# Moving VectorE's value subtraction and the row setup of batches 1 to 3 in a fused attention and expert kernel

**Trace summary.** The page is one execution under the profiler, slowest core; times in us unless marked ns, Lnnn a source line. Parts: engine busy times, 40 slices in busy tenths (PEclk is TensorE's granted clock), DMA queues, the critical chain, the costliest instruction groups (busy, mean ns, idle before and its releaser), DMA issues.

```text
span 639.2 us, 9964 instructions
## 1 busy us (share of the span) xinstructions
PE 581.6 (91%) x3765; PEld 493.5 (77%) x3765; DVE 405.7 (63%) x703; ACT 331.8 (52%) x564; POOL 259.6 (41%) x250
## 2 busy tenths in 40 slices
PE   7887989888988898988999999999999999999795
PEld 5666888788777887976776677888888878888684
DVE  5634367445844485537898978867676766767551
ACT  4335633654346443552867673656556464656350
POOL 4583418441755166433444532233424142423122
PEclk9897999999989999999999989999999999999899
DMA  8991039002910020000000594899999989999442
GB/s 298 422 413 68 2 145 368 13 1 83 393 52 1 1 67 2 1 1 1 1 2 2 193 398 156 322 347 337 337 335 331 349 305 347 317 352 329 142 149 82
DMA packets 22223, 119.27 MB, mean 187 GB/s; under 512 B 2640, under 2 KB 8912, under 8 KB 14096
## 3 DMA queue, kind: packets, MB, share of 16 engines
q1 hardware_dynamic: 17808, 112.48, 46.5%
q0 software_dynamic: 4368, 6.16, 4.6%
HBM read 113.52 MB, written 6.42 MB: 188 GB/s over the span
## 4 chain that ended last, share of the span: by engine, by line
PE 67%; DVE 11%; DMA 7%; ACT 6%; issue 4%; POOL 4%; POOLq 0%; SPq 0%; ACTq 0%; DVEq 0%
PE psum L1634 15%; PE psum L1413 13%; PE psum L1651 11%; PE psum L1367 10%; PE psum L1271 9%; DMA region_w<-normed_rows,tokens 5%; ACT wide_high L668 2%; POOL wide_low L557 2%; ACT region_s L707 2%; PE psum L1329 2%; DVE wide_low L974 2%; DVE turned_low L1027 2%; DVE head_max L943 2%; DVE region_a L948 1%; PE psum L1304 1%
## 5 line engine op out<-in xcount | busy, mean ns | idle before, releaser
L668 ACT ACTIVATE wide_high<-region_a 128x1024 fp32r<-128x1024 f32 (+1 forms) x108 | 107.4, 994 | 105.1 <-PE psum L1634 101.2
L1101 DVE TENSOR_TENSOR wide_low<-region_a,wide_high 128x1024 fp32r<-128x1024 f32 x92 | 112.3, 1223 | 59.0 <-ACT wide_high L668 59.0
L1413 PE MATMUL psum<-turned_high,wide_low 128*128 128x256 f32 x256 | 80.4, 314 | 28.3 <-DVE turned_low L1027 27.8
L1651 PE MATMUL psum<-region_a,region_w 128*128 128x256 f32 x368 | 83.3, 379 | 0.0
L1634 PE MATMUL psum<-wide_low,turned_high 128*128 128x512 f32 x184 | 78.8, 428 | 0.3 <-DVE turned_high L1203 0.2
L1651 PEld LDWEIGHTS psum<-region_a,region_w 128*128 128x128 f32 x368 | 69.6, 190 | 10.0
L1413 PEld LDWEIGHTS psum<-turned_high,wide_low 128*128 128x128 f32 x256 | 50.0, 195 | 32.4 <-issue 32.3
L668 ACT ACTIVATE turned_high<-psum 128x512 fp32r<-128x512 f32 x64 | 38.2, 597 | 70.3 <-PE psum L1413 64.1
L1027 DVE TENSOR_TENSOR turned_low<-psum,turned_high 128x512 fp32r<-128x512 f32 x64 | 42.8, 686 | 49.7 <-ACT turned_high L668 49.7
L1413 PE MATMUL psum<-turned_low,wide_high 128*128 128x256 f32 x256 | 73.5, 287 | 0.0
L1413 PE MATMUL psum<-turned_high,wide_high 128*128 128x256 f32 x256 | 73.5, 287 | 0.0
(11 more groups left out here) (220 smaller groups left out, 1198.7 us busy)
## 6 DMA issues: line engine op xcount, KB each, us to landing
region_a<-up_weights_dram SPq DMA_DIRECT2D x23, 2048.0 KB, 9.7
region_a<-down_weights_dram SPq DMA_DIRECT2D x23, 1024.0 KB
region_w<-ctx_cols_dram SPq DMA_DIRECT2D x32, 512.0 KB, 9.0
region_a<-ctx_dram SPq DMA_DIRECT2D x16, 1024.0 KB, 11.8
third_weights<-third_weights_dram SPq DMA_DIRECT2D x1, 1035.0 KB, 25.4
residual<-x_dram SPq DMA_DIRECT2D x4, 256.0 KB, 7.2
sums_by_token<-residual SPq DMA_DIRECT2D x2, 512.0 KB, 9.3
normed_rows<-region_s SPq DMA_DIRECT2D x4, 256.0 KB, 6.5
```

The lines of the kernel that those rows point to most:

```text
L668: return nc.scalar.activation(dst, src, ACT.Copy)
L1101: nc.vector.tensor_tensor(w_lo[:, k % RING], group_of(k), w_hi[:, k % RING].bitcast(F32), ALU.subtract).then_inc(low_ready, 1)
L1413: last = nc.tensor.matmul(bank[6 + c][:, 0:NTOK], v[:, value_slot(b, g), k, c * P:(c + 1) * P], p[:, g % 2, k, :], start=g == 0 and k == 0 ...
L1651: last = nc.tensor.matmul(to[:, 0:D], hidT[n][:, ic * P:(ic + 1) * P], rows, start=ic == 0, stop=ic == IC - 1)
```

**Timings so far.**

| | before |
|---|---|
| median of 3 runs | 634.75 us (634.33 to 637.23) |
| profiled execution | 640.98 us, span 639.2 us |
| TensorE (PE) busy | 581.6 us, 91% |
| VectorE (DVE) busy | 405.7 us, 63% |
| ScalarE (ACT) busy | 331.8 us, 52% |
| GpSimd (POOL) busy | 259.6 us, 41% |
| DMA | 119.27 MB, mean 187 GB/s |

**Computes.**

```python
# x: (4, 256, 256), ctx_1024: (4, 4096, 256)
x = x + xattn(layernorm(x), ctx_1024)   # below
x = x + attn(layernorm(x))              # 16 heads, window of 64, 1024 rows in all
x = x + ffn(layernorm(x))               # 8 experts, two per row, silu(gate) * up, then down

def xattn(bert, know):                  # d_k = 256
    bf = einsum('bqd,kd->bqk', bert, w1_w) + w1_b
    attn = softmax(einsum('bqd,bkd->bqk', bf, know) / sqrt(d_k))
    output = einsum('bqk,bkd->bqd', attn, know)
    return concatenate([bert, output], -1) @ w2_w.T + w2_b
```

**Modification.** Three things. VectorE subtracts the value group `g + 2` after the probabilities of an odd group `g`, where it was `g + 4`, and no longer subtracts group 3 ahead of group 0. In batch 0, the statistics of the rows of batches 1 to 3 come after score chunks 0, 1 and 2 and their normalisation after chunks 2, 3 and 4; all are turned after chunk 5, into banks 7, 0 and 1, and copied out after ScalarE's last split; GpSimd takes chunks 1, 3, 5 and 7 instead of 2, 4, 6 and 7, and adds the bias of `add_b2` in the value stage. The gate and up weights lie in DRAM as two rows of 8 KB for each partition, where it was one of 16 KB.

```diff
--- before.py
+++ after.py
@@ -61,9 +61,10 @@
 WARM_ROUTED = [1, 1, 6, 4, 2, 1]
 RING = 3
 UPS = 3
-SETUP_AT = {0: 1, 2: 2, 4: 3}
+SETUP_AT, SETUP_BANK = CHUNKS - 3, [6, 7, 0, 1]
+STATS_AT, NORM_AT, ADD_AT = [0, 1, 2], [2, 3, 4], [2, 6, 8, 10]
 RAW, SPLIT, VALS = 6, 3, 6
-ON_POOL = [[2, 4, 6, 7], [2, 4, 6], [2, 4, 6], [2, 4, 6]]
+ON_POOL = [[1, 3, 5, 7], [2, 4, 6], [2, 4, 6], [2, 4, 6]]
 TURN_FREE = [14, 16, 12]
 PARTS = 3
 FILL_AT = {0: (2, 0), 1: (2, 1), 2: (1, 2), 3: (1, 3), 5: (3, 0), 6: (3, 1), 7: (2, 2), 8: (2, 3), 9: (3, 2), 10: (3, 3)}
@@ -106,7 +107,7 @@
         ctx_sb = [region_a[:, n * KT * D:(n + 1) * KT * D].rearrange("p (t d) -> p t d", t=KT) for n in range(2)]
         scores = [region_s[:, n * KEYS:(n + 1) * KEYS] for n in range(TPB)]
         raw = [region_w[:, n * DC * BANK:(n + 1) * DC * BANK].rearrange("p (c n) -> p c n", c=DC) for n in range(RAW)]
-        xn = [scores[0][:, (BATCH + s) * BANK:(BATCH + s) * BANK + TPB * D].rearrange("p (t d) -> p t d", t=TPB) for s in range(BATCH)]
+        xn = [scores[s % 2][:, (CHUNKS - 2 + s // 2) * BANK:(CHUNKS - 1 + s // 2) * BANK].rearrange("p (t d) -> p t d", t=TPB) for s in range(BATCH)]
 
         qT_f, k_side_f, v_wide_f, sl0, sl1, sl2, sl3 = cut(region_a, [DC * TOK, SIDES * DC * TOK, BATCH * KEPT] + [HPC * P] * 4)
         qT = qT_f.rearrange("p (c n) -> p c n", c=DC)
@@ -390,14 +391,14 @@
                 if j < E:
                     return rows[j:j + 1]
                 sp.wait_ge(owner_ready, 1)
-                return rows[bass.ds(sp.value_load(owner[0:1, j - E:j - E + 1], min_val=0, max_val=E - 1), 1), :, :]
+                return rows[bass.ds(sp.value_load(owner[0:1, j - E:j - E + 1], min_val=0, max_val=E - 1), 1)]
 
             def load_up(j):
                 n = j % UPS
                 rows = expert_of(up_weights, j)
                 if j >= UPS:
                     sp.wait_ge(low_ready, (j - UPS + 1) * 4)
-                sp.dma_start(w_up[n], rows.rearrange("a p n -> p (a n)")).then_inc(up_loaded[n], 16)
+                sp.dma_start(w_up[n].rearrange("p (m n) -> p m n", m=2), rows.rearrange("a m p n -> p (a m) n")).then_inc(up_loaded[n], 16)
 
             def load_down(j):
                 n = j % 2
@@ -541,9 +542,9 @@
                 nc.gpsimd.tensor_tensor(part, part, obr[:, :].rearrange("p (a d) -> p a d", a=1).broadcast_to([P, TPB, D]),
                                         ALU.add).then_inc(biased, 1)
 
-            pool.wait_ge(b2_loaded, 16)
             def add_b2(b):
                 part = xr[:, b * TPB:(b + 1) * TPB, :]
+                pool.wait_ge(b2_loaded, 16)
                 pool.wait_ge(xn_ready, (b + 1) * TPB)
                 nc.gpsimd.tensor_tensor(part, part, b2r[:, :].rearrange("p (a d) -> p a d", a=1).broadcast_to([P, TPB, D]),
                                         ALU.add).then_inc(b2_added, 1)
@@ -556,8 +557,6 @@
                     pool.wait_ge(ctxT_high, b * CHUNKS + ch + 1)
                     nc.gpsimd.tensor_tensor(ctxT_lo[:, split_of(b, ch)], raw[(b * CHUNKS + ch) % RAW], ctxT_hi[:, split_of(b, ch)].bitcast(F32),
                                             ALU.subtract).then_inc(ctxT_low_pool, 1)
-                    if b == 0:
-                        add_b2(ON_POOL[0].index(ch))
                     if b > 0 and ch == 4:
                         rows_normed(b - 1)
                     if b > 0 and ch == 6:
@@ -574,6 +573,8 @@
                     if g % 2 == 0:
                         pool.wait_ge(val_high, b * highs + g + 1 - sum(h < g for h in HIGH_ACT))
                         nc.gpsimd.tensor_tensor(val_lo[:, at], part, val_hi[:, at].bitcast(F32), ALU.subtract).then_inc(val_low_pool, 1)
+                    if b == 0 and g in ADD_AT:
+                        add_b2(ADD_AT.index(g))
 
 
             pool.wait_ge(pv_done, BATCH * PAIRS + FIRST)
@@ -593,7 +594,7 @@
                     rows_biased(BATCH - 1)
 
 
-            pool.indirect_dma_start(out=xg[AHEAD - 1], out_offset=None, in_=up_weights.rearrange("e p (a n) -> (e p a) n", n=D),
+            pool.indirect_dma_start(out=xg[AHEAD - 1], out_offset=None, in_=up_weights.rearrange("e m p (a n) -> (e m p a) n", n=D),
                                     in_offset=bass.IndirectOffsetOnAxis(ap=spare_i[:, 0:1], axis=0)).then_inc(spare_gathered, 16)
             for s in range(2):
                 pool.wait_ge(rstd3_ready, s + 1)
@@ -669,7 +670,7 @@
 
             def setup_copy(b):
                 act.wait_ge(setup_turned, b + 1)
-                copy(xnT[:, :, b * NTOK:(b + 1) * NTOK], bank[6 + b % 2].rearrange("p (c n) -> p c n", c=DC)).then_inc(setup_out, 1)
+                copy(xnT[:, :, b * NTOK:(b + 1) * NTOK], bank[SETUP_BANK[b]].rearrange("p (c n) -> p c n", c=DC)).then_inc(setup_out, 1)
 
             def queries_high_part(b):
                 act.wait_ge(queries_done, b + 1)
@@ -716,13 +717,14 @@
                         ctx_out(ch)
                         if b == 0 and ch == 0:
                             queries_high_part(0)
-                        if b == 0 and ch == 1:
-                            for s in range(1, BATCH):
-                                deviation(0, s)
+                        if b == 0 and ch - SPLIT in STATS_AT:
+                            deviation(0, STATS_AT.index(ch - SPLIT) + 1)
+                        if b == 0 and ch == CHUNKS - 2:
                             act.wait_ge(consts, N_CONST)
                             nc.scalar.activation(act_pause[:, 1:2], zeros[:, 0:1], ACT.Exp)
-                        if b == 0 and ch - 1 in SETUP_AT:
-                            setup_copy(SETUP_AT[ch - 1])
+                    if b == 0:
+                        for s in range(1, BATCH):
+                            setup_copy(s)
                     if b > 0:
                         rows_turned(b - 1)
                     probs(0, 0)
@@ -1002,9 +1004,6 @@
                     if b == 0:
                         ctx_low(b, 0)
                         queries_low(0)
-                        for s in range(1, BATCH):
-                            dve.wait_ge(x_loaded[s], 16)
-                            statistics(range(s * TPB, (s + 1) * TPB))
                     for ch in range(CHUNKS):
                         if ch + 1 < CHUNKS and ch + 1 not in ON_POOL[b]:
                             ctx_low(b, ch + 1)
@@ -1015,12 +1014,16 @@
                             if ch == CHUNKS - 1:
                                 dve.wait_ge(scores_out, b * (CHUNKS * TPB) + ch * TPB + t + 1 + FIRST)
                                 nc.vector.tensor_reduce(nmax[:, t:t + 1], cmax[:, t, :], axis=X_AXIS, op=ALU.max, negate=True).then_inc(max_ready, 1)
-                        if b == 0 and ch < BATCH - 1:
-                            normalise(0, ch + 1, xn[ch + 1])
+                        if b == 0 and ch in STATS_AT:
+                            s = STATS_AT.index(ch) + 1
+                            dve.wait_ge(x_loaded[s], 16)
+                            statistics(range(s * TPB, (s + 1) * TPB))
+                        if b == 0 and ch in NORM_AT:
+                            s = NORM_AT.index(ch) + 1
+                            normalise(0, s, xn[s])
                         if b > 0 and ch == 0:
                             outputs(b - 1)
                     value_low(1)
-                    value_low(3)
 
                     def probs_low(g):
                         dve.wait_ge(probsT_high, b * PAIRS + g + 1)
@@ -1039,8 +1042,8 @@
                             first_values(2)
                         if b == BATCH - 1 and g == 4:
                             first_values(3)
-                        if g % 2 == 1 and g + 4 < PAIRS:
-                            value_low(g + 4)
+                        if g % 2 == 1 and g + 2 < PAIRS:
+                            value_low(g + 2)
                         if b + 1 < BATCH and g == 2:
                             queries_low(b + 1)
                     if b + 1 < BATCH:
@@ -1280,12 +1283,10 @@
 
             def setup_turn(b):
 
-                if b >= 2:
-                    pe.wait_ge(setup_out, b - 1)
                 pe.wait_ge(xn_ready, (b + 1) * TPB)
                 for c in range(DC):
                     for t in range(TPB):
-                        last = turn(bank[6 + b % 2][:, (c * TPB + t) * P:(c * TPB + t + 1) * P], xn[b][:, t, c * P:(c + 1) * P])
+                        last = turn(bank[SETUP_BANK[b]][:, (c * TPB + t) * P:(c * TPB + t + 1) * P], xn[b][:, t, c * P:(c + 1) * P])
                 last.then_inc(setup_turned, 1)
 
             def queries(b):
@@ -1388,8 +1389,9 @@
                         score(ch)
                         if b > 0 and ch == 0:
                             fused(b - 1)
-                        if b == 0 and ch in SETUP_AT:
-                            setup_turn(SETUP_AT[ch])
+                        if b == 0 and ch == SETUP_AT:
+                            for s in range(1, BATCH):
```

(3 more changed lines are left out.)

**Forecast.** The prediction took TensorE to bound the kernel. From 634.75 us it subtracted 27 us for the value stage and 6 us for batch 0's scores, giving 601.75, say 602 us, with a range of 595 to 610 us.

**Effect.** The kernel now needs 5.2% less time.

The changed kernel takes 602.05 us (median of 4 runs, 601.06 to 603.22), the kernel before 634.85 us beside it: a ratio of 0.9477, 95% interval 0.9446 to 0.9509. The profiled execution took 601.06 us, span 599.3 us. Lines of the kernel after are one to three higher than before (L1415 for L1413, L1030 for L1027).

The account below looks back on a forecast made before the run.

Parts of the forecast that it names:

- The term: Value stage: VectorE's value subtraction two groups ahead instead of four frees TensorE's wait for low probabilities, 27 us.
- 25 us of the wait: Value stage: 25 of TensorE's 27.8 us waiting for VectorE's low part of the turned probabilities would vanish.
- 2 more at the starts of batches: Batch starts: an exponential and the split also leave the path, about 2 us more.
- The failed step: Batch 0's scores: turning all rows after chunk 5, with statistics spread out, returns about 6 of 6.7 idle us.
- The 29 us of batch 1: Batch 1's scores as yardstick for batch 0's: TensorE busy 28.50 of 29 us at clock 1.00.
- 2.9 us for rows: Batch 0's scores: turning rows inside the early chunks causes 2.9 us of waiting in one place.
- one microsecond for VectorE holding up one chunk: Batch 0's scores: VectorE, taking chunks 2, 4 and 6, may hold up chunk 4 by a microsecond.
- The 8 KB rows: Expert stage: two rows of 8 KB do nothing, since TensorE is busy 58.94 of 60 us.

**Why the total was right and one of its terms wrong.**

**The main cause: VectorE no longer stands for ScalarE's split.** The prediction gave 27 us to VectorE subtracting the low part of a value group two groups before its use instead of four. This was right. With that edit alone the kernel took 607.21 us against 635.21 us, a ratio of 0.954 (0.949 to 0.960), or 26 to 33 us; the whole change has 0.948. VectorE works its list in order. Four groups ahead, it met the subtraction of groups 3, 7, 11 and 15 before ScalarE had split them, and the low part of the turned probabilities, which TensorE needed next, stood behind it. With only those groups subtracted later, and the others four ahead as before, the kernel took 604.49 us: the reason is their split, not the distance as such. TensorE's wait for the low probabilities fell from 27.8 us (17 waits, on average 1.6 us and not the 1.7 us of the prediction) to 3.4 us: the waits inside the value stages went but for 0.2 us, and those at their starts fell from 10.6 us to 3.2 us. Over all eight profiles, the four value stages together (from the first matmul behind a batch's scores to the last one with its values) took 174.6 to 176.1 us in the three kernels where VectorE asks for ScalarE's groups four ahead, and 144.3 to 145.1 us in the five where it asks two ahead: about 31 us.

**The term was small because the clock came back too.** The prediction took 25 us of the wait and 2 more at the starts of batches. The value stretches of the two profiles differ by 31.5 us. TensorE's idle time in them fell by 24.4 us, all of it this wait, which already holds the starts, so the 2 us beside it have no source in the traces. The other 7.1 us are TensorE's busy time. Two of the stretches had run at a mean granted clock of 0.93 and 0.96 before and run at 1.00 after; busy time in these two fell by 3.2 and 2.3 us. Here are the starts of the value stages of batches 0 and 1 in the kernel before (length, PE, PEld, DVE, ACT, POOL, clock, DMA share, GB/s):

```profile
48.00:51.20 3.20, 0.40 (x4) 0.16 (x2) 1.35 (x3) 3.20 (x8) 1.37 (x2) 0.89 0.77 310
51.20:58.00 6.80, 6.71 (x34) 6.74 (x35) 2.61 (x5) 1.83 (x5) 1.89 (x2) 0.55 0.02 9
...
117.00:120.40 3.40, 0.51 (x6) 0.30 (x4) 1.46 (x3) 3.30 (x9) 0.00 (x0) 1.00 0.00 0
120.40:126.00 5.60, 5.60 (x48) 5.60 (x48) 3.75 (x11) 3.02 (x8) 1.91 (x2) 1.00 0.00 0
```

In batch 0 TensorE worked 0.40 us in 3.20 us while it waited for the first low probabilities, and was then granted 0.55 of its 2.4 GHz, close to the lower level of 1.2 GHz, for the 6.8 us that follow. The same wait in batch 1 was followed by a clock of 1.00, so the drop does not come after each such wait. But of the 12 value stages in the three profiles with these waits 7 ran at 0.93 to 0.96, and of the 20 in the five profiles without them none ran below 1.00.

**The failed step: turning all rows of batches 1 to 3 after chunk 5 of batch 0's scores, with their statistics spread out, "should return about 6 of the 6.7 idle us".** With the new order of batch 0 alone the kernel took 634.35 us against 635.21 us, a ratio of 0.9996 (0.9965 to 1.0028): nothing that can be measured. The 29 us of batch 1 that the prediction held against batch 0's scores run past the end of that batch's scores at 113.0 us, so they were no measure of the gain. The old waits went: 2.9 us for rows, as forecast, and 3.8 us for GpSimd's low part, which the prediction did not name. But TensorE now waited 5.4 us for VectorE's low part, in three waits. The prediction allowed one microsecond for VectorE holding up one chunk, and did not reckon with VectorE's instructions meeting GpSimd's. In the new order they meet GpSimd's subtractions of chunks 3, 5 and 7: a subtraction that takes 1.22 us alone took 3.09 us in the changed kernel, and two normalisations that take 0.74 us together took 2.32 and 2.91 us, each until GpSimd's instruction had ended. With those three GpSimd subtractions cut to a few columns and the rest of their low parts left out, the changed kernel took 595.46 us instead of 602.05 us, and batch 0's scores ended at 36.57 us instead of 43.03 us: 6.5 us, of which 4.1 us are the wait, and most of the rest TensorE's granted clock, which rose from 0.95 to 1.00 (its busy time in these scores fell from 26.2 to 24.0 us). With chunks 3 and 5 given to VectorE and all computation kept, it took 598.36 us. So the standing of VectorE is what took the forecast gain away. How much of the 6.5 us needs the new order is open: no run cut GpSimd short in the old one.

The trace of the kernel before already had such a meeting, from which the price could have been read:

```profile
22.24 1.28 POOL L548 TENSOR_TENSOR residual<-residual,b_rows 128x512 f32<-128x512 f32 x1
...
22.58 1.41 DVE L903 TENSOR_SCALAR region_s<-residual,ln_mean_var,ln_rstd 128x256 f32<-128x256 f32 x2
...
26.46 0.74 DVE L903 TENSOR_SCALAR region_s<-residual,ln_mean_var,ln_rstd 128x256 f32<-128x256 f32 x2
```

Beside GpSimd's addition the pair of normalisations took 1.41 us, alone 0.74 us.

The Trainium skill, "SBUF — State Buffer", section "Who interferes with whom", says of the two engines' shared port pair: "Whoever issues first gets the shared pair for the whole instruction; the other **fully blocks** (not throttle)." There a VectorE instruction with two SBUF inputs contends with a GpSimd instruction that reads SBUF, and one in a mode that uses both ports contends with GpSimd; a `tensor_scalar` that also writes out its accumulator does not go into that mode. The trace agrees: the subtraction and the normalisations stood until GpSimd's end, while GpSimd's own subtractions kept their 2.37 to 2.41 us, and an eviction with an accumulator took its usual 0.69 us at 13.17 us, under GpSimd's subtraction of chunk 1 (11.85 to 14.26 us). It also shows the other order. Where VectorE had begun first, GpSimd stood:

```profile
35.61 1.63 DVE L967 TENSOR_TENSOR wide_low<-region_w,wide_high 128x1024 fp32r<-128x1024 f32 x1
...
36.24 2.14 POOL L575 TENSOR_TENSOR wide_low<-region_a,wide_high 128x512 fp32r<-128x512 f32 x1
```

GpSimd's instruction, 1.29 us alone, ended at 38.38 us, 1.14 us after VectorE's.

**The 8 KB rows: right in the time, too simple in the mechanism.** The prediction said that laying the gate and up weights in two rows of 8 KB does nothing. Alone it gave 634.41 us against 635.21 us, a ratio of 0.9988 (0.9957 to 1.0019). Yet TensorE's wait for the rows that GpSimd gathers for the experts was 0.2 or 0.3 us in all four profiles with 8 KB rows, and 4.7 to 5.4 us in three of four with 16 KB. The Trainium skill, "DMA: Bandwidth & Descriptors", section "Queues, rings and completion order", says that each DMA engine takes turns between queues by whole packets. The profile counts 22223 packets before and 25167 after, 128 more for each of the 23 loads, so a 16 KB row counted as one packet. Whether the engines take turns by these packets, and whether a gather waited behind one, no run here shows; eight profiles do not settle that the rows are the cause.

**The total was right partly by luck.** 27 and 6 us were forecast, 33 in all; 32.8 us were measured. The value stage brought up to four more than its term (31.5 us between the two profiles), and batch 0's scores about five less (1 us).

**What to carry to other kernels.**

When an engine works ahead on another engine's output, count in both lists when that output is made: a look-ahead that passes the producer turns into a wait for all that stands behind it. When work is spread between VectorE and GpSimd, price an instruction with the two overlapping, from a row where both run; a move that fills VectorE's idle time may put it under GpSimd's instruction, as the new order of batch 0 did here. Look for a term's own reading after a right total: here one error hid another.

**What the runs showed of the hardware.**

Two forms of VectorE instruction that met a running GpSimd subtraction did not slow down in proportion but stood until its end: a subtraction of 1.22 us ended 1.08 us after GpSimd's, two normalisations (0.74 us together) 0.48 us after it, or 0.14 us where the first of the two was done before GpSimd began. GpSimd stood in the same way where VectorE had begun first (2.14 us instead of 1.29 us). Such meetings stand before the three waits, 5.1 us, of TensorE for VectorE's low part; with GpSimd's subtractions cut short 1.0 us was left. A wait of TensorE costs twice when the clock falls after it: 2.8 us of idle time in 3.2 us were followed by 6.8 us at a granted clock of 0.55, though the same wait one batch later was followed by a clock of 1.00. Gathers of rows beside 2 MB loads in 16 KB rows landed late in some executions and not in others (about 251 or 243.8 us of the expert stretch), so a profile of one execution can show 7 us that the median does not have.
